# Post-norm attention and ternary FFN layer: the FFN1 bias added by TensorE, and dummy matmuls in four places of each row

**Profiler page.** How to read it: one execution, slowest core, us unless ns; L and a number is a source line. 1 busy time by engine, 2 the same in 40 slices (tenths; PEclk the granted TensorE clock), 3 DMA queues, 4 the chain that set the end, 5 groups by cost and what they waited for, 6 DMA issues and landing times.

```text
span 1176.7 us, 28808 instructions
## 1 busy us (share of the span) xinstructions
PE 973.5 (83%) x10628; PEld 772.5 (66%) x10628; DVE 813.6 (69%) x2900; ACT 704.1 (60%) x1401; POOL 612.6 (52%) x951
## 2 busy tenths in 40 slices
PE   4798887988798888979798898879888797977866
PEld 2474776766676676767577676767677676666644
DVE  3785868678685867768686767768686867866222
ACT  3254765849485665848476584848567584835613
POOL 1124464655656555655655466565645465554522
PEclk8587899989999898999899899989989998997967
DMA  8654334344452543454263434445254434431000
GB/s 194 71 87 74 48 64 81 60 80 74 75 91 38 93 64 73 66 92 74 58 92 55 81 61 79 75 79 86 39 95 63 81 57 74 74 61 33 11 9 18
DMA packets 58026, 81.82 MB, mean 70 GB/s; under 512 B 8736, under 2 KB 28704, under 8 KB 57888
## 3 DMA queue, kind: packets, MB, share of 16 engines
q1 hardware_dynamic: 57888, 79.99, 40.9%
HBM read 20.19 MB, written 8.39 MB: 24 GB/s over the span
## 4 chain that ended last, share of the span: by engine, by line
PE 47%; ACT 22%; DVE 14%; issue 9%; POOL 4%; DMA 2%; SPq 1%; DVEq 0%; ACTq 0%; POOLq 0%
PE shared L538 24%; PE st L500 8%; PE shared L586 7%; DVE mx L899 7%; ACT probs L749 6%; ACT hidden L825 5%; PE mx L516 5%; ACT hid_hi L828 4%; ACT x L807 2%; PE shared L558 2%; ACT oT_x1T_hi L813 1%; DVE rmax L899 1%; ACT qk_hi L773 1%; POOL probs L1059 1%; PE shared L599 1%
## 5 line engine op out<-in xcount | busy, mean ns | idle before, releaser
L899 DVE CUSTOM_DVE_ANT_0 mx<-mx,band 128x384 f32<-128x384 f32 (+1 forms) x1024 | 479.0, 517 | 250.4 <-PE mx L516 245.5
L749 ACT ACTIVATE probs<-st 128x384 f32<-128x384 f32 (+1 forms) x768 | 365.3, 524 | 186.8 <-PE st L500 183.6
L516 PE MATMUL mx<-k_stack,q_stack 48*128 48x384 f32 (+1 forms) x1024 | 290.7, 371 | 22.3 <-DVE rmax L899 17.2
L1059 POOL TENSOR_SCALAR_AFFINE_SELECT probs<-probs 128x512 f32<-128x512 f32 (+1 forms) x256 | 127.8, 524 | 311.0 <-ACT probs L749 311.0
L500 PE MATMUL st<-q_stack,k_stack 50*128 50x384 f32 (+1 forms) x1024 | 266.7, 355 | 12.3 <-ACT probs L749 7.0
L500 PEld LDWEIGHTS st<-q_stack,k_stack 50*128 50x128 f32 x1024 | 183.8, 209 | 63.7 <-issue 30.7
L516 PEld LDWEIGHTS mx<-k_stack,q_stack 48*128 48x128 f32 x1024 | 186.0, 210 | 50.0 <-DVE rmax L899 39.5
L586 PE MATMUL shared<-probs,v_aug 128*32 128x384 f32 (+1 forms) x2048 | 165.1, 448 | 9.4 <-POOL probs L1063 7.2
L538 PE MATMUL shared<-w2q,hid_hi 64*128 64x256 f32 x1024 | 158.3, 306 | 2.0 <-POOL hid_lo L1104 1.7
L538 PE MATMUL shared<-w2q,hid_lo 64*128 64x256 f32 x1024 | 150.2, 295 | 0.0
L899 DVE DVE_READ_ACCUMULATOR2_ANT rmax<- 128x1 f32 x1024 | 144.2, 141 | 0.0
(11 more groups left out here) (99 smaller groups left out, 1883.5 us busy)
## 6 DMA issues: line engine op xcount, KB each, us to landing
q_stack<-qk_hi SPq DMA_DIRECT2D x128, 128.0 KB, 4.2
k_stack<-qk_hi SPq DMA_DIRECT2D x128, 128.0 KB, 5.0
x_raw<-in_xT SPq DMA_DIRECT2D x16, 512.0 KB, 5.8
q_stack<-qk_lo SPq DMA_DIRECT2D x64, 128.0 KB, 3.9
k_stack<-qk_lo SPq DMA_DIRECT2D x64, 128.0 KB, 5.5
y<-in_x SPq DMA_DIRECT2D x16, 512.0 KB, 6.3
out<-x SPq DMA_DIRECT2D x32, 256.0 KB, 2.2
probs<-in_w2T SPq DMA_DIRECT2D x1, 1024.0 KB, 10.2
```

Source lines behind the costliest of these rows:

```text
L516: mm = pe.matmul(PMX[i % N_MAX][:, col:col + n], SQ[rows, hd, W * m:W * m + W], SK[rows, hd, k0:k0 + n], start=True, stop=True)
L749: act.activation(PR[:, v % 2, g // 2, lo:lo + n], PST[i % N_SCORE][:, 0:n], ACT.Exp, scale=SCALE) \
L899: mx = dve.tensor_tensor_reduce(ps, ps, band, 1.0, -3e38, ALU.add, ALU.max, RMAX[:, g, m:m + 1])
L1059: pool.affine_select(out=pr_before, in_=pr_before, compare_op=ALU.is_ge, fill=0.0, base=0, pattern=[[0, n], [1, W]], channel_multiplier=-1)
```

**Timings so far.**

| | before |
|---|---|
| time, median of 3 runs (lowest to highest) | 1170.96 us (1170.34 to 1171.37) |
| time of the profiled execution | 1178.41 us |
| span of its profile | 1176.7 us |
| busy: TensorE matmul / weight load | 83% / 66% |
| busy: VectorE / ScalarE / GpSimd | 69% / 60% / 52% |
| mean granted TensorE clock | 0.904 |
| chain that ended last | TensorE 47%, ScalarE 22%, VectorE 14%, issue 9% |
| hidden L825 and hid_hi L828 (ScalarE) in that chain | 5% and 4% |
| ScalarE L825, bias and ReLU out of PSUM, x128 | 87.1 us, 680 ns each |
| ScalarE L828, rounded copy of it, x128 | 80.8 us, 631 ns each |
| GpSimd L1104, rest of the hidden, x64 | 82.5 us, 1289 ns each |
| VectorE L982, rest of the hidden, x64 | 51.9 us, 810 ns each |

**Task.**

```python
qkv = x @ Wqkv + bqkv
scores = einsum(q, k_window) / 16; mask |kpos - qpos| <= 128
x = layernorm(x + (softmax(scores) @ v_window) @ Wout + bout)
Wq1, Wq2 = ternary(W1), ternary(W2)        # clip(round(W / (mean|W| + 1e-5)), -1, 1)
h = relu(x @ Wq1.T + b1)                   # 256 -> 1024
x = layernorm(x + h @ Wq2.T + b2)          # 1024 -> 256
```

**Change tried.** Four things are changed together.

1. The FFN1 bias is put into PSUM by a matmul of b1 rows (hi and lo) with ones, 512 columns per bank, ahead of each pair of FFN1 blocks. ScalarE then writes the rounded hidden straight from PSUM with one ReLU; VectorE makes the rest of all eight blocks straight from PSUM. The tile `hidden` and GpSimd's share are gone, and a bank pair is free only when VectorE has read it.
2. `warm` issues dummy pairs of 512 columns, behind `pair_free` and ahead of the side step's other waits: four pairs at the o transposes, four at the out-projection, two at each of the four u transposes, two at the x1 transposes. In the last step it is 14 pairs at the x1 transposes and 8 at the first FFN1 pair instead. Fourteen short pairs run at the very start.
3. The preparation of the weights is reordered: the FFN weights are loaded later, the V part of the weight split is apart, the sums and thresholds are made at the start of the attention of row 0, and quantising is divided between VectorE and GpSimd.
4. The lag of VectorE's f1 step goes from 2 to 0 and of f2 from 1 to 0.

```diff
-LAG = {"ln1": 3, "ln2": 0, "qk": 0, "ut": 0, "ot": 1, "x1t": 0, "f1": 2, "op": 0, "f2": 1}
+LAG = {"ln1": 3, "ln2": 0, "qk": 0, "ut": 0, "ot": 1, "x1t": 0, "f1": 0, "op": 0, "f2": 0}
+WARM_END = {"x1t": 14, ("f1", 0): 8}
+WARM_UP = 14
+WARM = {"ot": 4, "op": 4, "ut": 2, "x1t": 2}
...
+            for _ in range(WARM_UP):
+                for i, rows in enumerate((LOWER, UPPER)):
+                    pe.matmul(PG[:, i, 0:P], IDN[rows, :], IDN[rows, :], start=True, stop=True)
...
+            def warm(out, times, width=S):
+
+                for _ in range(times):
+                    for i, rows in enumerate((LOWER, UPPER)):
+                        pe.matmul(out[i][:, 0:width], WQKV[0][rows, 0, 0:P], WQKV[0][rows, 1, 0:width], start=True, stop=True)
...
-            def in_halves(out, terms, filled, passed, ready=None):
+            def in_halves(out, terms, filled, passed, ready=None, bias=None):
...
+                if bias is not None:
+                    for k, rows in enumerate((LOWER, UPPER)):
+                        pe.matmul(out[k][:, :], bias(rows), ONES_R[rows, :], start=True, stop=False, skip_group_check=True)
...
                 out = pair_free(k, b) if fresh else [PG[:, 2 * k + i, :] for i in range(2)]
+                if fresh:
+                    warm(out, (WARM_END if at == B else WARM).get(step, 0))
...
                     in_halves(out, [[(slice(0, S), columns_of(f)(kc), x1T(a, kc)) for kc in range(KC) for a in range(2)]
-                                    for f in (2 * p, 2 * p + 1)], s_f1f, passed, x1T_half)
-                    reader[k] = [(s_hr, FC, 2 * p + 2, dr)]
+                                    for f in (2 * p, 2 * p + 1)], s_f1f, passed, x1T_half,
+                              lambda rows: B1R[rows, P * p:P * p + P])
+                    reader[k] = [(s_hl, FC, 2 * p + 2, dr)]
...
                     for i, f in enumerate((2 * p, 2 * p + 1)):
-                        n = FC * r + f
-                        if n > 1:
-                            act.wait_ge(*rest_done(n - 2))
-                        act.activation(H32[:, i, :], PG[:, 2 * k + i, :], ACT.Relu, bias=B1C[:, f:f + 1]) \
-                            .then_inc(s_hr, 1)
-                        act.wait_ge(s_hr, n + 1)
-                        act.activation(HID[0][:, f, :], H32[:, i, :], ACT.Identity).then_inc(s_hh, 1)
+                        act.activation(HID[0][:, f, :], PG[:, 2 * k + i, :], ACT.Relu).then_inc(s_hh, 1)
...
-                        if f not in REST_ON_POOL:
-                            dve.wait_ge(s_hh, FC * r + f + 1)
-                            dve.tensor_tensor(HID[1][:, f, :], H32[:, i, :], HID[0][:, f, :].bitcast(F32),
-                                              ALU.subtract).then_inc(s_hld, 1)
+                        dve.wait_ge(s_hh, FC * r + f + 1)
+                        dve.scalar_tensor_tensor(HID[1][:, f, :], PG[:, 2 * k + i, :], 0.0,
+                                                 HID[0][:, f, :].bitcast(F32), ALU.max, ALU.subtract).then_inc(s_hl, 1)
...
                 for v in range(QUADS):
-                    if at == -1 and v == 1:
+                    if at == -1 and v == 0:
+                        v_weights()
+                    if at == 0 and v == 0:
                         other_weights()
-                    if at == -1 and v == 2:
                         thresholds()
-                        quantise(0)
-                    if at == 0 and v < 3:
-                        quantise(v + 1)
+                        dve.wait_ge(s_thr, 1)
+                        for n in range(len(DVE_CHUNKS)):
+                            quantise(n)
```

More of the change, by code:

```diff
@@ L71 @@
 N_SCORE, N_MAX = BANKS
-REST_ON_POOL = (0, 2, 4, 6)
 X1_ON_DVE = ()
@@ L226, in postln_layer @@
         W2Q = sb("w2q", [P, FC, D], F32R)
-        B1C = sb("b1_cols", [P, FC])
+        B1R = sb("b1_rows", [P, FC * P // 2], F32R)
+        ONES_R = sb("ones", [P, S], F32R)
         BQK = sb("bqk", [P, 4])
@@ L279, in postln_layer, with chunk @@
         FLAT = "p c n -> p (c n)"
[L280 to L289, removed]
+        PRF = [PR[:, k].rearrange("p g w -> p (g w)") for k in range(2)]
+        WQRAW = PRF[0][:, 0:KC * 3 * D].rearrange("p (c n) -> p c n", c=KC)
+        W2RAW = PRF[1][:, 0:FC * D]
+        WORAW = PRF[1][:, FC * D:FC * D + KC * D]
+        W1RAW = [X1[:, :, :].rearrange(FLAT), PRF[1][:, FC * D + KC * D:FC * D + KC * D + FF]]
+        B1RAW = O[:, 0:2, :].rearrange(FLAT)
+        def chunk(n):
+            if n < 4:
+                return W2RAW[:, S * n:S * n + S], W2Q[:, 2 * n:2 * n + 2, :].rearrange(FLAT), 1
+            k, at = int(n < 6), S * (n % 2)
+            return W1RAW[k][:, at:at + S], W1Q[:, k, at:at + S], 0
+        DVE_CHUNKS, POOL_CHUNKS = (0, 1, 4), (2, 3, 5, 6, 7)
         s_wq = sem("wqkv_in")
@@ L300, in postln_layer @@
         s_b2 = sem("bout_b2_in")
+        s_b1 = sem("b1_in")
+        s_b1h = sem("b1_hi_done")
+        s_b1l = sem("b1_lo_done")
         s_abs = sem("abs_sums_done")
@@ L305, in postln_layer @@
         s_wsplit_l = sem("weights_lo")
-        s_quant = sem("weights_quantised")
+        s_quant_d = sem("weights_quantised_by_dve")
+        s_quant_p = sem("weights_quantised_by_pool")
+        s_below_d = sem("weights_below_by_dve")
+        s_below = sem("weights_below_by_pool")
+        s_above = sem("weights_above_by_pool")
         s_x = sem("x_in")
@@ L386, in _ @@
             sp.dma_start(WQRAW, wqkv.rearrange("(c p) n -> p c n", p=P)).then_inc(s_wq, 16)
-            sp.dma_start(BQK[:, :], bqk).then_inc(s_small, 16)
-            sp.dma_start(BV[:, :], bv).then_inc(s_small, 16)
             def more_weights():
-                for k in range(2):
+                sp.dma_start(WORAW.rearrange("p (c n) -> p c n", c=KC), wout.rearrange("(c p) n -> p c n", p=P)) \
+                    .then_inc(s_wo, 16)
+                sp.dma_start(W2RAW.rearrange("p (c n) -> p c n", n=D), w2T.rearrange("(c p) n -> p c n", p=P)) \
+                    .then_inc(s_w2, 16)
+                for k in range(KC):
                     sp.dma_start(W1RAW[k], w1T[P * k:P * k + P]).then_inc(s_w1, 16)
[L393 to L396, removed]
+                for row in (0, 32, 64, 96):
+                    blocks = b1.rearrange("(c i n) -> i c n", i=2, n=P)[row // 64:row // 64 + 1]
+                    sp.dma_start(B1RAW[row:row + 1].rearrange("a (c n) -> a c n", n=P), blocks).then_inc(s_b1, 16)
                 sp.dma_start(BOUT[:, :], bout[None, :].to_broadcast([P, D])).then_inc(s_b2, 16)
@@ L409, in stack @@
                 heads = slice(4 * ih, 4 * ih + 4)
[L410 to L413, removed]
+                for part, done in ((0, s_qkh), (1, s_qkl)):
+                    sp.wait_ge(done, 4 * r + 2 * c + 2)
+                    for dst, j, terms in ((SQ, 2 * c, (0, 1, 0)), (SK, 2 * c + 1, (0, 0, 1))):
+                        for t in range(3):
+                            if terms[t] == part:
+                                rows = slice(64 * c + 16 * t, 64 * c + 16 * t + 16)
+                                sp.dma_start(dst[rows, heads, :].bitcast(F32), QK[j][part][half, :].bitcast(F32)) \
+                                    .then_inc(s_stk[v], 16)
             def step(b, at):
@@ L426, in step @@
                         stack(b + 1, v, at == -1)
+                        if at == -1 and v == 1:
+                            more_weights()
                     elif kind == "store" and post:
@@ L494, in scores @@
                         pe.wait_ge(s_stk[(v + 2) % 4], 96 * (b + v // 2) + 96)
+                if at == 0 and v == 0 and i == 1:
+                    pe.wait_ge(s_thr, 1)
                 if not (at == 0 and v == 0 and i < N_SCORE):
@@ L537, in in_halves @@
                             cols, lhs, rhs = terms[k][n]
-                            mm = pe.matmul(out[k][:, cols], lhs(rows), rhs(rows), start=(swap == 0 and n == 0),
+                            mm = pe.matmul(out[k][:, cols], lhs(rows), rhs(rows), start=(swap == 0 and n == 0 and bias is None),
                                            stop=(swap == 1 and n == count - 1), skip_group_check=True)
@@ L619, in side_work @@
                     left, right, col = (XT, WQKV, 2 * D) if name == "vp" else (OT, WOUT, 0)
-                    if name == "op" and first:
-                        pe.wait_ge(s_wsplit_h, 2)
-                        pe.wait_ge(s_wsplit_l, 2)
+                    if first:
+                        pe.wait_ge(s_wsplit_h, 2 if name == "vp" else 3)
+                        pe.wait_ge(s_wsplit_l, 2 if name == "vp" else 3)
                     def tokens_of(t):
@@ L717, in _, with v_weights, weight_sums @@
             act.wait_ge(s_wq, 16)
[L718 to L732, removed]
-                act.wait_ge(s_wo, 16)
-                act.wait_ge(s_const, CONSTANTS)
-                act.activation(WOUT[0][:, :, :], WORAW, ACT.Identity).then_inc(s_wsplit_h, 1)
```

(68 more changed lines are left out.)

77 lines of the change are left out of this document (35 added, 42 removed).

**Estimate beforehand.** Mid-row, the prediction took TensorE's own order as the bound: waits for small results of other engines, then half clock. 3.5 us per row times 16 gave 56 us, plus about 7 us at the ends: 1171 - 63 = 1108 us, range 1075 to 1140.

**Outcome.** Run time went down by 5.8%.

| | before | after |
|---|---|---|
| median of 4 runs each | 1171.16 us | 1103.97 us (1100.87 to 1111.59) |
| ratio, with 95% interval | | 0.9421 (0.9374 to 0.9468) |
| span of the profiled execution | 1176.7 us | 1101.4 us |
| mean granted TensorE clock | 0.904 | 0.961 |
| TensorE / VectorE / ScalarE / GpSimd busy | 83 / 69 / 60 / 52% | 91 / 77 / 56 / 50% |

What follows compares the result with a forecast made beforehand.

Steps and rivals of the forecast that it cites:

- 3.5 us per row: Whole row: 0.7 x 1.3 + 0.9 x 1.8 + 1.5 - 0.5 us saved; times 16, 56 us.
- 7 us at the ends: Start and end of the kernel, where the clock is low too: about 7 us saved together.
- 0.7 x 1.3 us for the clock: Behind the third u transposes: a low-clock stretch worth 26 x 0.051 = 1.3 us per row, credited at 0.7.
- 0.5 us for dummies behind a bank wait: One u transpose per row waits on its bank pair; its dummies come behind the wait and add 0.5 us.
- 0.9 x 1.8 = 1.6 us per row: Out-projection: a low-clock stretch worth about 1.8 us per row, credited at 0.9.
- 0.111 and 0.060 us per matmul: TensorE's chain: 26 matmuls took 2.88 us in a low stretch (0.111 each), 20 alike 1.20 us at full clock (0.060).
- 1.5 us per row: FFN1: ScalarE loses 5 us per row, TensorE gains 0.9 us of bias pairs, VectorE 3 us; 1.5 us credited.
- where the prediction said 3: VectorE in FFN1: four more rests and slower ones add 3 us per row.
- 18 pairs of 0.23 us: Dummies in a row's waits: near 0.23 us per 512-column pair at full clock, four 0.9 us, two 0.5 us, mostly fitting.

**Why the prediction was right in sum, and wrong in where the time is.**

The prediction said 1108 us, by 3.5 us per row and 7 us at the ends; measured are 1103.97 us, and in the traces 4.6 us per row. The main cause of the 5.8% is a shorter row, and two of its parts were separated on the chip. VectorE's addition of FFN2's first half, made one row maximum earlier (the lag of its f2 step from 1 to 0) and nothing else, took the kernel before from 1176.34 to 1145.22 us, a ratio of 0.9731. The dummies in the rows, put on top of that, gave 1114.14 us, a ratio of 0.9482. What is left, the FFN1 path with the reordered start and end and the f1 lag, leads to 1103.97 us and 0.9421, a step that the intervals (0.9428 to 0.9535 and 0.9374 to 0.9468) do not keep clear of noise.

1. **The stretch of the second FFN2 half: the step that failed.** The prediction gave it 0.7 x 1.3 us for the clock, minus 0.5 us for dummies behind a bank wait: 0.4 us. Measured are 2.35 us (13.60 to 11.25 us), and none of it is the dummies': with no dummies in the rows the stretch took 11.15 us. The cause is one place in VectorE's order. Its addition of FFN2's first half stood behind a row maximum whose matmul came after the probabilities times v in TensorE's program; TensorE waited 1.1 us for that addition and then 0.8 us for a row maximum, and in eight of 14 rows it then worked at half clock for a while. With the addition one row maximum earlier, and nothing else changed in the kernel before, the stretch fell from 13.60 to 11.13 us: 1.65 us of this is the waits, since the rows that had been at full clock fell from 12.79 to 11.14 us, and the rest is the low clock, which no row has any more. The prediction saw the bank wait in the trace and took it as given; the change of the f2 lag, which removes it, has no term in the sum. With that lag back in the kernel after, that kernel took 1128.40 us, 24 us more.

2. **The out-projection: right in mechanism.** Forecast were 0.9 x 1.8 = 1.6 us per row. The out-projection stretch fell by 1.16 us (14.62 to 13.46 us), and taking the dummies out of the kernel after made it 1.72 us longer, its granted clock 0.78 instead of 1.00, and the kernel 37 us longer (1141.15 us). The dummies also kept up the clock behind the x1 transposes, where the stretch took 3.52 us with them and 4.17 us without. That stretch was at full clock in the kernel before (3.51 us), and with the old FFN1 and the f2 lag at 0 it fell in only some rows (3.65 us in the mean); so the dummies are worth 2.4 us per row with the new FFN1 and 1.5 us with the old one. By medians, on different chips, that is 37 and 31 us.

3. **Prices at the two clocks.** The prediction took 0.111 and 0.060 us per matmul from the chain. In the trace before, pairs of 256 columns start 0.213 us apart where the clock is low and about 0.12 us apart where it is high. The Trainium skill, page "TensorE: Matmul & The Clock Gate", section "Wait — 56ns, not 53.3ns?", has back-to-back matmuls start N / 1.2 GHz apart at the low clock and N / 2.4 GHz plus about 2.5 ns at the high one, an estimate of 213 and 109 ns for 256 columns. The trace agrees with it at the low clock and is a little above it at the high one. As to when the clock falls: behind waits of 1.20 and 1.76 us at the o transposes and ahead of the out-projection the matmuls started 0.21 us apart and the stretch had a clock of 0.78 in the kernel without dummies in its rows, and with dummies in those waits it was 1.00. By the Trainium skill, page "TensorE: Matmul & The Clock Gate", section "HAM oscillation — how this bites in real kernels", a wait for a DMA between bursts of matmuls lets the gate fall, and the next burst begins at half rate. This case's traces agree with it in kind, with waits for small results of other engines, none over 1.8 us.

4. **FFN1: too high, and a mixture of effects.** Forecast were 1.5 us per row. From the x1 transposes' copy to the end of the FFN1 stretch the row fell by 0.87 us (22.57 to 21.70 us): the first part rose by 0.23 us, with the bias pairs, and the second fell by 1.10 us. That ScalarE's pass was on the path in the kernel before is argued and not shown: writing the hidden in two passes again, with all else as after, cost 38 us, but there the bank pair also stays taken until both passes and VectorE's rest are done. VectorE's rests went from 51.9 to 82.1 us, 1.9 us per row where the prediction said 3. Without dummies the FFN1 path with its companions gave nothing that can be told from noise (1145.22 and 1141.15 us, and 64.87 us per row in both traces), with them 10 us (1114.14 to 1103.97 us). The traces show where the gain went without them: FFN1 was 0.75 us shorter, and the two stretches ahead of it, at a clock of 0.78, together 0.77 us longer.

5. **The dummies' cost.** The prediction let 18 pairs of 0.23 us mostly fit in waits. They do: a group of four pairs takes 0.44 us more than one of two, which is 0.22 us a pair, the wait ahead of the out-projection fell from 1.7 to 0.8 us by as much as four pairs fill, and the stretch of the second FFN2 half takes 11.13 us with its two pairs at full clock and 11.15 us without. The 0.5 us per row for dummies behind a bank wait did not come. The f2 lag took that wait away; and with that lag back the dummies did stand behind it (1.06 us), but the stretch took the 12.8 us that it had taken without them, as the wait for the row maximum behind it fell from 0.76 to 0.24 us. What the dummies may cost lies elsewhere: in one of 14 rows after, the clock fell in the probabilities times v, 1.7 us, which it did in no such row without them.

6. **The ends.** Forecast were 7 us beyond 16 rows. The two spans differ by 75.3 us; 16 rows of 4.6 us are 73.6 us of it, which leaves 1.7 us. The last row from out-projection to out-projection gained 7.1 us, more than the others. The new start and the dummies in the last step were not taken apart, so how this divides stays open.

That the forecast total lay near the measured one is in part luck, since errors met: 1.9 us per row too little for the second FFN2 half and 0.2 us per row in stretches that were not priced, against 0.5 us too much for the out-projection, 0.6 us too much for FFN1 and some 5 us too much for the ends. These are sizes of the profiled executions, whose difference is 8 us more than that of the medians (67.2 us), so the first of them is rather smaller in a median execution.

**What to carry to other kernels.**

When TensorE waits for a bank, look at what the engine that frees it does ahead of that read: here one addition stood behind a reduction whose input TensorE would only make later, and moving it ahead by one unit was worth 2.7%, nearly half of what the whole change brought. The low clock behind the waits went with them, without a dummy. Dummy matmuls paid here where they fill a wait ahead of a dense stretch and the granted clock of that stretch is low; they must be tried as a set, since taking some away moved the fall of the clock to another stretch. And a pass taken off one engine is priced net of what it puts on the others and of when it frees a bank: a second pass cost 38 us when put back into the new form, while the whole rearrangement gained about 10 us with the clock held, and nothing clear of noise without.

**What was not expected of the hardware.**

With dummies at only two of the four places, the clock fell in the middle of the row in the probabilities times v (32 matmuls in 4.05 us, otherwise 2.36 us), behind waits of 0.96 and 0.52 us. The same waits are there without a fall in the kernel with the f2 lag at 0 and no dummies in the rows, in each of the 14 rows, and in the kernel with all dummies in 13 of 14 rows; in the fourteenth it fell just so. The waits alone thus do not decide whether the clock falls; what else does is open. In the same way the kernel before took F to G in 14.2 us in some rows and in 12.8 us in others, with the same program. The runs with dummies at two places also differed among themselves by 1.6% (1120.61 to 1138.22 us), in step with their mean clock (0.939 to 0.919).
